# Second expert stage of a two-stage kernel: the output copied during the last expert, whose rows are written straight to the output

## The chip, the cores and the metric

One core of one Trainium2 chip runs the kernel. Times are device microseconds of one execution; a kernel's time is the median of its runs. The span of a profile goes from the first to the last instruction of one profiled execution.

## The reference

The kernel computes three residual stages on x, which is 2 x 1024 tokens of 256 floats: half of an expert layer, an attention layer, and half of an expert layer again with the same weights. The expert layer is what the change touches:

```python
x = x + 0.5 * moe(layernorm(x), Wg, w1, w2)
x = x + attention(layernorm(x))
x = x + 0.5 * moe(layernorm(x), Wg, w1, w2)
```

In `moe`, a softmax over 8 experts picks two for each token. Each expert takes at most 640 tokens (1.25 x 2048 x 2 / 8), in the order in which they chose it, computes `relu(x @ w1[e]) @ w2[e]` with 1024 hidden values, and the result is added to the token's row times the token's gate. A token that comes after the 640th of its expert gets nothing from it. So 8 x 640 = 5120 places stand for 4096 choices, and some stay empty.

## The kernel before, in words

`program` (from line 1648 on) calls `ffn` with tag "a", then the attention functions, then `ffn` with tag "b". The change is in `ffn`, and only where `out_dram` is given, which is stage b alone; names in the profile carry the stage's letter (`down_b`, `ysb_b`).

`ffn` first normalises the tokens, writes them to HBM (`normalised`), routes them, and works out for each of 8 x 5 row tiles of 128 places the token to fetch (`row_in`), the row to add to (`row_out`) and the gate (`rscale`). The `row_out` of an empty place is a spare row past the 2048 tokens. Beside that SyncE copies the residual x to an HBM tensor `accumulated` (`acc` in the code), with 640 spare rows behind it (lines 283 to 288). Then come the experts, one after the other:

- **GpSimd** gathers an expert's rows by indirect DMA into `xe`, five DMAs of 128 rows of 1 KB (`gather`, line 314), two experts ahead of their use. `add(e, r)` (lines 319 to 324) waits until tile r of expert e stands in `ysb` (`y_ok`) and issues an indirect DMA that adds its 128 rows to `accumulated` and raises `added` by 16 when it has landed. GpSimd's program is written out, expert by expert, in order.
- **TensorE** turns the gathered rows (`turn_rows`), multiplies by w1 into `up` (`up_product`) and by w2 into two PSUM banks `down[0]` and `down[1]`, used in turn (`down_tile`, lines 431 to 446). From its third tile on, `down_tile` waits until `y_ok` says that the bank has been read. The order is: up part of expert e, then the five down tiles of expert e, with the turning of the rows of expert e + 1 between them. The loop over experts is a hardware loop; the five down tiles of the last expert stand behind it.
- **ScalarE** splits the weights and the hidden values into a rounded part, and copies each down tile, times `rscale`, from PSUM into `ysb` (`copy_down`, line 530). The copies of expert e - 1 stand at the head of loop step e, those of the last expert behind the loop.
- **VectorE** makes the remainders of the split values (`rest_w2`, `rest_rows`, `rest_relu`, line 680). Behind the loop it has no work.
- **SyncE** loads each expert's weights as soon as the buffers are free (lines 294 to 298). At the end it waits for every add, copies the 2048 token rows of `accumulated` to the output in one DMA within HBM, and waits for it:

```python
            sp.wait_ge(added, 16 * ROWTILES * EXPERTS)
            if out_dram is not None:
                sp.dma_start(out_dram, acc[0:TOKENS, :]).then_inc(s_out, 16)
                sp.wait_ge(s_out, 16)
```

The order of work is that in which each engine's program is written, held together by semaphores.

Of the kernel before, what the change touches and what calls it, by code (L numbers as in the profile page):

```python
# [13 lines left out]
ALU = mybir.AluOpType  # L14
# [4 lines left out]
BATCH, SEQ, D = 2, 1024, 256  # L19
TOKENS = BATCH * SEQ  # L20
TILES = TOKENS // P
KD = D // P
EXPERTS, TOPK, DFF = 8, 2, 1024
CAP = -(-5 * TOKENS * TOPK // (4 * EXPERTS))
ROWTILES = CAP // P
# [57 lines left out]
def ffn(nc, X, x_dram, Wg, w1, w2, xn_dram, acc, consts, out_dram, norm, tag):  # L83
# [11 lines left out]
    with ExitStack() as ctx:  # L95
        def sb(name, shape, dt):
            return ctx.enter_context(nc.sbuf_tensor(f"{name}_{tag}", shape, dt))

        def ps(name, shape, dt=F32):
            return ctx.enter_context(nc.psum_tensor(f"{name}_{tag}", shape, dt))  # L100

        def sem(name):
            return ctx.enter_context(nc.semaphore(f"{name}_{tag}"))
# [55 lines left out]
        row_out = sb("row_out", [P, BLOCKS], U32)  # L159
        rscale = sb("rscale", [P, BLOCKS], F32)  # L160
# [6 lines left out]
        xe = sb("xe", [P, ROWTILES, D], F32)  # L167
# [4 lines left out]
        ysb = sb("ysb", [P, ROWTILES, D], F32)  # L172
# [4 lines left out]
        down = [ps(f"down{i}", [P, BANK]) for i in range(2)]  # L177
# [12 lines left out]
        s_passed = sem("passed")  # L190
# [17 lines left out]
        xe_in = [sem(f"xe_in{r}") for r in range(ROWTILES)]  # L208
# [4 lines left out]
        turned = sem("turned")  # L213
# [5 lines left out]
        down_ok = sem("down_ok")  # L219
        y_ok = sem("y_ok")  # L220
        added = sem("added")
        s_out = sem("s_out") if out_dram is not None else None
# [7 lines left out]
        NT = len(TURNS)  # L230
# [11 lines left out]

        NH = 2 * KF
        ACCS = 2


        PIECES = (0, 10, 20, 28, CHOICES)
# [6 lines left out]
        def wait(eng, s, value):  # L254

            if not isinstance(value, int) or value > 0:
                eng.wait_ge(s, value)
# [3 lines left out]
        @block.sync  # L261
        def _(sp):
            def load_x(g):
                sp.dma_start(X[:, g * LNT:(g + 1) * LNT, :],
                             tokens(x_dram)[:, g * LNT:(g + 1) * LNT, :]).then_inc(s_x[g], 16)

            if first:
                load_x(0)
            sp.dma_start(identf[:, :], consts["identf"]).then_inc(s_gates_in, 16)
            sp.dma_start(wg[:, :, :], Wg.rearrange("(k p) e -> p k e", p=P)).then_inc(s_gates_in, 16)  # L270
            if first:
                for g in range(1, LNG):
                    load_x(g)
            for dst, src in ((before[:, :], consts["before"]), (onesb[:, :], consts["onesb"]),
                             (iota[:, :, :], consts["iota"]), (restart[:, :], consts["restart"]),
                             (lane_iota[:, :], consts["lane_iota"]), (block_iota[:, :], consts["block_iota"]),
                             (lane[:, :], consts["lane"]), (tile_base[:, :], consts["tile_base"]),
                             (spare[:, :], consts["spare"])):
                sp.dma_start(dst, src).then_inc(s_const, 16)

            sp.dma_start(w1raw[:, :, :], w1_v[0]).then_inc(w1_in, 16)
            sp.dma_start(w2raw[:, :, :], w2_v[0]).then_inc(w2_in, 16)
            if first:
                sp.dma_start(acc[0:TOKENS, :], x_dram).then_inc(s_acc, 16)
                sp.dma_start(acc[TOKENS:TOKENS + CAP, :], x_dram[0:CAP, :]).then_inc(s_acc, 16)
            else:
                sp.dma_start(tokens(acc[0:TOKENS, :]), X[:, :, :]).then_inc(s_acc, 16)
                sp.dma_start(tokens(acc[TOKENS:TOKENS + CAP, :]), X[:, 0:ROWTILES, :]).then_inc(s_acc, 16)
            for g in range(LNG):
                sp.wait_ge(s_xn, LNT * (g + 1))  # L290
                sp.dma_start(tokens(xn_dram)[:, g * LNT:(g + 1) * LNT, :],
                             xn[:, g * LNT:(g + 1) * LNT, :]).then_inc(s_xnout, 16)
            with sp.Fori(1, EXPERTS) as e:

                sp.wait_ge(w1lo_ok, KD * e)
                sp.dma_start(w1raw[:, :, :], w1_v[e]).then_inc(w1_in, 16)
                sp.wait_ge(w2lo_ok, KF * e)
                sp.dma_start(w2raw[:, :, :], w2_v[e]).then_inc(w2_in, 16)

            sp.wait_ge(added, 16 * ROWTILES * EXPERTS)  # L300
            if out_dram is not None:
                sp.dma_start(out_dram, acc[0:TOKENS, :]).then_inc(s_out, 16)
                sp.wait_ge(s_out, 16)

        @block.gpsimd
        def _(pool):


            def gather(e):

                wait(pool, turned, NT * e)
                pool.sem_inc(s_passed, 1)
                for r in range(ROWTILES):
                    pool.indirect_dma_start(  # L314
                        out=xe[:, r, :], out_offset=None, in_=xn_dram[:, :],
                        in_offset=bass.IndirectOffsetOnAxis(ap=row_in[:, e * ROWTILES + r:e * ROWTILES + r + 1],
                                                            axis=0)).then_inc(xe_in[r], 16)

            def add(e, r):
                pool.wait_ge(y_ok, ROWTILES * e + r + 1)  # L320
                pool.sem_inc(s_passed, 1)
                pool.indirect_dma_start(  # L322
                    out=acc[:, :], out_offset=bass.IndirectOffsetOnAxis(
                        ap=row_out[:, e * ROWTILES + r:e * ROWTILES + r + 1], axis=0),
                    in_=ysb[:, r, :], in_offset=None, compute_op=ALU.add).then_inc(added, 16)


            pool.wait_ge(s_block, 1)
            for c in range(LP):
                a, b = PIECES[c], PIECES[c + 1]  # L330
                pool.tensor_tensor(facts[:, a:b, 2, :], facts[:, a:b, 0, :], tile_base[:, a:b].rearrange(  # L331
                    "p (c o) -> p c o", o=1).to_broadcast([P, b - a, BLOCKS]), ALU.mult).then_inc(bases_ok, 1)
            pool.wait_ge(s_xnout, 16 * LNG)
            pool.wait_ge(rows_ok, 1)
            gather(0)
            gather(1)
            pool.wait_ge(rows_ok, 2)
            pool.wait_ge(s_acc, 16 * ACCS)
            for e in range(EXPERTS):
                for r in range(ROWTILES):  # L340
                    if r == TAKEN and e + 2 < EXPERTS:
                        gather(e + 2)
                    add(e, r)

        @block.tensor
        def _(pe):
# [118 lines left out]
        def _(act):  # L465
# [59 lines left out]
            def copy_down(e, r):  # L525
                act.wait_ge(down_ok, ROWTILES * e + r + 1)
                at = rscale[:, e * ROWTILES + r:e * ROWTILES + r + 1] if isinstance(e, int) else \
                    rscale[:, bass.ds(e * ROWTILES + r, 1)]

                act.activation(ysb[:, r, :], down[r % 2][:, 0:D], ACT.Copy, scale=at).then_inc(y_ok, 1)  # L530
# [19 lines left out]
            with act.Fori(1, EXPERTS) as e:  # L550
# [6 lines left out]
                up_part(e)  # L557

                act.wait_ge(added, 16 * ROWTILES * e)
            for r in range(ROWTILES):  # L560
                copy_down(EXPERTS - 1, r)

        @block.vector
        def _(dve):
# [110 lines left out]
            def rest_relu(e, n):  # L675
                for i in (2 * n, 2 * n + 1):
                    c, f = divmod(i, KF)
                    dve.wait_ge(hhi_ok, NH * e + i + 1)
                    a = c * HALFCAP
                    dve.scalar_tensor_tensor(hlo[:, f, a:a + HALFCAP], up[i % 4][:, 0:HALFCAP], 0.0,  # L680
                                             hhi[:, f, a:a + HALFCAP].bitcast(F32),
                                             ALU.max, ALU.subtract).then_inc(hlo_ok, 1)
# [7 lines left out]
            def up_part(e):  # L690
                for n in range(KF):
                    rest_relu(e, n)
                    if isinstance(e, int) and e == 0 and n == LAST_TURN_AFTER // 2:
                        rest_rows(0, NT - 1, FIRST_BANKS[NT - 1])
                    rest_w2(e, n)
                    if isinstance(e, int) and e == 0 and n == WEIGHTS_AFTER // 2 + 1:
                        add_weights()
# [5 lines left out]
            with dve.Fori(1, EXPERTS) as e:  # L703
                for r in range(NT):
                    if r < KD:
                        rest_w1(e, r)
                    rest_rows(e, r)
                up_part(e)


CHUNK = 512
# [1011 lines left out]
```

## Time and profile before

| what | us |
|---|---|
| time before, median of 3 runs | 945.04 |
| lowest and highest of the 3 | 941.61, 952.16 |
| the profiled execution's own time | 951.07 |
| its span in the profile | 949.0 |
| of the profiled time outside the span (951.07 - 949.0) | 2.07 |

All starts in the rows count from the start of the span. The five engines run side by side; an instruction's idle time before it is named with what ended it. POOL is GpSimd, DVE VectorE, ACT ScalarE, PE TensorE, PEld its weight loads, SP SyncE; a q behind a name is the engine's sequencer or its DMA queue. A landing is the time from a DMA's issue to its semaphore. The span ends after the output copy has landed.

### The profile page before, as it was taken

What the parts mean: (1) busy time and instruction counts of PE and PEld (TensorE: products, weight loads), DVE (VectorE), ACT (ScalarE), POOL (GpSimd) and SP (SyncE); (2) the same over time, 40 slices, a digit from 0 to 9 for tenths busy, and PEclk for the clock granted to TensorE, in tenths of its full rate; (3) what the DMA queues carried; (4) which work ended last, traced back from release to release, by engine and by line L of the source; (5) the groups of instructions that cost most, each with busy time, mean ns of one, the idle gap of its engine ahead of it and who ended that gap; (6) DMA issues with size and microseconds to landing.
All of it is one profiled execution on the core that took longest, in us unless ns stands there. A gap on an engine that the chain in (4) does not pass through costs nothing. (4 is left out here: it accounts for less than half of the span.)

```text
span 949.0 us, 18062 instructions
## 1 busy us (share of the span) xinstructions
PE 842.7 (89%) x6604; PEld 705.1 (74%) x6604; DVE 547.8 (58%) x1295; ACT 478.8 (50%) x1062; POOL 259.3 (27%) x218
## 2 busy tenths in 40 slices
PE   6389999999993797899999999987479999999993
PEld 6389999999993675445555554367379999999993
DVE  6854455444541667868888885047854465444640
ACT  6144455444541441157787787736244455444540
POOL 0435334453312164000000000000335334553322
PEclk9999999999997695569999999896579999999997
DMA  9316453454314539502223000005415443554314
GB/s 323 130 46 142 127 118 90 99 144 126 73 17 97 162 120 247 114 1 53 53 53 103 3 3 2 1 1 184 176 50 140 127 112 86 112 138 127 78 17 116
DMA packets 61178, 92.76 MB, mean 98 GB/s; under 512 B 8376, under 2 KB 49976, under 8 KB 60152
## 3 DMA queue, kind: packets, MB, share of 16 engines
q1 hardware_dynamic: 45768, 71.12, 24.8%
q0 software_dynamic: 15360, 20.98, 13.4%
q8 instruction: 31, 0.51, 0.2%
q14 instruction: 19, 0.16, 0.1%
HBM read 68.62 MB, written 27.53 MB: 101 GB/s over the span
## 5 line engine op out<-in xcount | busy, mean ns | idle before, releaser
L1257 DVE TENSOR_REDUCE a_piecemax<-a_ring 128x1 f32<-128x512 f32 (+1 forms) x256 | 150.4, 647 | 19.2 <-PE a_ring L1228 10.0
L1478 ACT ACTIVATE a_probs<-bank 128x512 f32<-128x512 f32 (+1 forms) x256 | 128.7, 578 | 62.6 <-PE bank L1216 44.3
L1228 PE MATMUL a_ring<-kt,qt 50*128 50x512 f32 (+3 forms) x384 | 130.7, 459 | 5.9 <-DMA qt<-q_parts 5.2
L1391 PE MATMUL bank<-qt,kt 52*128 52x512 f32 (+1 forms) x256 | 104.1, 485 | 4.0 <-PEq L739 1.7
L680 DVE SCALAR_TENSOR_TENSOR hlo_a<-up_a,hhi_a 128x320 fp32r<-128x320 f32 x128 | 62.9, 491 | 75.0 <-ACT hhi_a L522 72.0
L680 DVE SCALAR_TENSOR_TENSOR hlo_b<-up_b,hhi_b 128x320 fp32r<-128x320 f32 x128 | 62.9, 491 | 74.9 <-ACT hhi_b L522 72.0
L322 POOL DMA_INDIRECT accumulated<-ysb_b,row_out_b x40 | 62.8, 1570 | 122.9 <-ACT ysb_b L530 115.4
L322 POOL DMA_INDIRECT accumulated<-ysb_a,row_out_a x40 | 62.8, 1570 | 122.9 <-ACT ysb_a L530 115.3
L445 PE MATMUL down_b<-w2hi_b,hhi_b 128*128 128x256 f32 x320 | 92.2, 288 | 0.0
L445 PE MATMUL down_a<-w2hi_a,hhi_a 128*128 128x256 f32 x320 | 92.2, 288 | 0.0
L445 PE MATMUL down_a<-w2hi_a,hlo_a 128*128 128x256 f32 x320 | 90.6, 283 | 0.0
L445 PE MATMUL down_b<-w2hi_b,hlo_b 128*128 128x256 f32 x320 | 90.6, 283 | 0.0
L445 PE MATMUL down_a<-w2lo_a,hhi_a 128*128 128x256 f32 x320 | 90.5, 283 | 0.0
L445 PE MATMUL down_b<-w2lo_b,hhi_b 128*128 128x256 f32 x320 | 90.5, 283 | 0.0
L1391 PEld LDWEIGHTS bank<-qt,kt 52*128 52x128 f32 x256 | 45.8, 196 | 56.8 <-ACT a_probs L1478 38.8
L1407 PE MATMUL bank<-a_probs,a_vg 128*32 128x512 f32 (+3 forms) x768 | 83.5, 523 | 0.2 <-ACT a_probs L1475 0.2
L422 PE MATMUL up_b<-xthi_b,w1hi_b 128*128 128x320 f32 x256 | 80.1, 313 | 1.5 <-DVE xtlo_b L672 1.5
L422 PE MATMUL up_a<-xthi_a,w1hi_a 128*128 128x320 f32 x256 | 80.1, 313 | 1.5 <-DVE xtlo_a L672 1.5
L1228 PEld LDWEIGHTS a_ring<-kt,qt 50*128 50x128 f32 x384 | 71.1, 215 | 13.1 <-DVE a_piecemax L1257 6.5
L422 PE MATMUL up_a<-xtlo_a,w1hi_a 128*128 128x320 f32 x256 | 79.7, 311 | 0.0
L422 PE MATMUL up_b<-xtlo_b,w1hi_b 128*128 128x320 f32 x256 | 79.7, 311 | 0.0
L422 PE MATMUL up_a<-xthi_a,w1lo_a 128*128 128x320 f32 x256 | 79.6, 311 | 0.0
(283 smaller groups left out, 2111.4 us busy)
## 6 DMA issues: line engine op xcount, KB each, us to landing
w1raw_a<-in_L_ffn_w SPq DMA_DIRECT2D x8, 1024.0 KB, 6.2
w2raw_a<-in_L_ffn_w SPq DMA_DIRECT2D x8, 1024.0 KB, 5.0
w1raw_b<-in_L_ffn_w SPq DMA_DIRECT2D x8, 1024.0 KB, 6.3
w2raw_b<-in_L_ffn_w SPq DMA_DIRECT2D x8, 1024.0 KB, 5.2
qt<-q_parts SPq DMA_DIRECT2D x16, 256.0 KB, 5.2
X<-in_L_attn_x SPq DMA_DIRECT2D x4, 512.0 KB, 5.6
normalised<-xn_a SPq DMA_DIRECT2D x4, 512.0 KB, 12.1
X<-accumulated SPq DMA_DIRECT2D x4, 512.0 KB, 5.8
```

Source lines behind the costliest of these rows:

```text
L322: pool.indirect_dma_start(out=acc[:, :], out_offset=bass.IndirectOffsetOnAxis(ap=row_out[:, e * ROWTILES + r:e * ROWTILES + r + 1], axis=0 ...
L422: mm = pe.matmul(o, w[:, k, f * P:(f + 1) * P], x[:, a:a + HALFCAP], start=(n == 0), stop=(n == 3 * KD - 1))
L445: mm = pe.matmul(o, h[:, f, r * P:(r + 1) * P], w[:, f, :], start=(n == 0), stop=(n == 3 * KF - 1))
L680: dve.scalar_tensor_tensor(hlo[:, f, a:a + HALFCAP], up[i % 4][:, 0:HALFCAP], 0.0, hhi[:, f, a:a + HALFCAP].bitcast(F32), ALU.max, ALU.sub ...
L1228: mm = pe.matmul(bank[:, at * w:(at + 1) * w], self.qt[lane:lane + MROWS, 2 * m + q, i * P:(i + 1) * P], self.kt[lane:lane + MROWS, m, k0: ...
L1257: dve.tensor_reduce(self.piecemax[:, par, p, i:i + 1, k0 // BANK], self.ring[use % len(self.ring)][:, 0:w], AX.X, ALU.max, negate=True).th ...
L1391: mm = pe.matmul(bank[:, 0:w], keys, qt[lane:lane + KROWS, 2 * n + p, q0:q0 + w], start=True, stop=True, skip_group_check=True)
L1407: mm = pe.matmul(oT[2 * HD * hh:2 * HD * (hh + 1), q0 - c * BANK:q0 - c * BANK + w], vg[:, n % 2, j, :], probs[r % NPROBS][:, hh, 0:w], st ...
L1478: act.activation(to[:, p, par, :], score[k % SCORES][:, 0:w], ACT.Exp).then_inc(expd, 1)
```

## The change

In stage b, with LAST = 7 for the last expert:

- SyncE waits only for the adds of experts 0 to 6, then copies `accumulated` to the output, waits for that copy, and then waits for the last expert's five DMAs, which still raise `added`.
- GpSimd runs its loop of gathers and adds for experts 0 to 6. Then it waits for their adds to land and for the last turning of rows, gathers the 5 x 128 sums that stand in `accumulated` for the last expert's rows into `xe`, waits for the output copy, and writes the five tiles of `ysb` by indirect DMAs without addition straight to the output. Rows past the 2048 tokens are out of the stated bound and are dropped.
- ScalarE's five copies of the last expert go. VectorE, behind its loop, waits for the fetched sums and for each down tile and writes `down * rscale + xe` into `ysb`.

```diff
+        LAST = EXPERTS - 1
...
-            sp.wait_ge(added, 16 * ROWTILES * EXPERTS)
-            if out_dram is not None:
+            if out_dram is None:
+                sp.wait_ge(added, 16 * ROWTILES * EXPERTS)
+            else:
+                sp.wait_ge(added, 16 * ROWTILES * LAST)
                 sp.dma_start(out_dram, acc[0:TOKENS, :]).then_inc(s_out, 16)
                 sp.wait_ge(s_out, 16)
+                sp.wait_ge(added, 16 * ROWTILES * EXPERTS)
...
+            def fetch_sums(r):
+                pool.indirect_dma_start(
+                    out=xe[:, r, :], out_offset=None, in_=acc[:, :],
+                    in_offset=bass.IndirectOffsetOnAxis(ap=row_out[:, LAST * ROWTILES + r:LAST * ROWTILES + r + 1],
+                                                        axis=0)).then_inc(xe_in[r], 16)
+            def write_rows(r):
+                pool.wait_ge(y_ok, ROWTILES * LAST + r + 1)
+                pool.sem_inc(s_passed, 1)
+                pool.indirect_dma_start(
+                    out=out_dram[:, :], out_offset=bass.IndirectOffsetOnAxis(
+                        ap=row_out[:, LAST * ROWTILES + r:LAST * ROWTILES + r + 1], axis=0),
+                    in_=ysb[:, r, :], in_offset=None, bounds_check=TOKENS - 1,
+                    oob_is_err=False).then_inc(added, 16)
...
-            for e in range(EXPERTS):
+            for e in range(EXPERTS if out_dram is None else LAST):
...
+            if out_dram is not None:
+                pool.wait_ge(added, 16 * ROWTILES * LAST)
+                pool.wait_ge(turned, NT * EXPERTS)
+                pool.sem_inc(s_passed, 1)
+                for r in range(ROWTILES):
+                    fetch_sums(r)
+                pool.wait_ge(s_out, 16)
+                for r in range(ROWTILES):
+                    write_rows(r)
...
-            for r in range(ROWTILES):
-                copy_down(EXPERTS - 1, r)
+            if out_dram is None:
+                for r in range(ROWTILES):
+                    copy_down(LAST, r)
...
+            if out_dram is not None:
+                dve.wait_ge(added, 16 * ROWTILES * LAST)
+                for r in range(ROWTILES):
+                    dve.wait_ge(xe_in[r], 16 * (EXPERTS + 1))
+                    dve.wait_ge(down_ok, ROWTILES * LAST + r + 1)
+                    dve.scalar_tensor_tensor(ysb[:, r, :], down[r % 2][:, 0:D],
+                                             rscale[:, LAST * ROWTILES + r:LAST * ROWTILES + r + 1], xe[:, r, :],
+                                             ALU.mult, ALU.add).then_inc(y_ok, 1)
```

## Rows read from the trace of the kernel before

**Rows 1.** The page's table of engines: busy time, share of the span, instructions

```profile
PE 842.7 (89%) x6604; PEld 705.1 (74%) x6604; DVE 547.8 (58%) x1295; ACT 478.8 (50%) x1062; POOL 259.3 (27%) x218
```

**Rows 2.** Chain of waits, 915 to 950 us: start, us, what

```profile
919.93 14.41 PE down_b L445 x120
...
934.36 0.48 ACT ysb_b L530
...
934.88 1.29 issue
936.17 1.78 POOLq L95
```

**Rows 3.** Timeline of the end (start, us, engine line operation)

```profile
932.73 1.57 POOL L322 DMA_INDIRECT accumulated<-ysb_b,row_out_b  x1 [1.33 <-ACT ysb_b L530]
...
936.39 1.56 POOL L322 DMA_INDIRECT accumulated<-ysb_b,row_out_b  x1 [2.09 <-issue]
940.09 0.61 SPq L302 DMA_DIRECT2D out<-accumulated  x1
```

**Rows 4.** DMA issues, 890 to 950 us: KB each, median us from issue to landing

```profile
accumulated<-ysb_b,row_out_b POOLq DMA_INDIRECT x10, 3.7
out<-accumulated SPq DMA_DIRECT2D x1, 8.5
```

**Rows 5.** Stretches of the end: engines' busy us, PEclk, DMA share, GB/s

```profile
943.00:946.00 3.00, 0.00 (x0) 0.00 (x0) 0.00 (x0) 0.00 (x0) 0.00 (x0) 0.50 0.93 350
946.00:949.00 3.00, 0.00 (x0) 0.00 (x0) 0.00 (x0) 0.00 (x0) 0.00 (x0) 0.50 0.00 0
```

**Rows 6.** Stretches of the last expert's up part, columns as in Rows 5

```profile
910.50:915.00 4.50, 4.50 (x33) 4.50 (x32) 3.32 (x8) 2.87 (x8) 0.00 (x0) 1.00 0.00 0
915.00:920.00 5.00, 5.00 (x36) 5.00 (x35) 3.90 (x9) 3.22 (x10) 0.00 (x0) 1.00 0.00 0
920.00:923.00 3.00, 3.00 (x27) 3.00 (x26) 0.87 (x3) 0.85 (x3) 0.00 (x0) 1.00 0.00 0
```

**Rows 7.** Timeline of GpSimd, 722 to 732 us, gathers and adds

```profile
727.42 0.95 POOL L314 DMA_INDIRECT xe_b<-normalised,row_in_b  x1 [0.30 <-issue]
728.67 0.95 POOL L314 DMA_INDIRECT xe_b<-normalised,row_in_b  x1 [0.30 <-issue]
729.92 1.62 POOL L322 DMA_INDIRECT accumulated<-ysb_b,row_out_b  x1 [0.30 <-issue]
```

**Rows 8.** DMA issues, 722 to 730 us

```profile
xe_b<-normalised,row_in_b POOLq DMA_INDIRECT x5, 2.8
accumulated<-ysb_b,row_out_b POOLq DMA_INDIRECT x2, 4.8
```

**Rows 9.** Timeline of GpSimd and ScalarE around the last expert's first tile

```profile
907.22 1.55 POOL L322 DMA_INDIRECT accumulated<-ysb_b,row_out_b  x1 [1.33 <-ACT ysb_b L530]
...
924.09 1.55 POOL L322 DMA_INDIRECT accumulated<-ysb_b,row_out_b  x1 [15.32 <-ACT ysb_b L530]
...
922.84 0.47 ACT L530 ACTIVATE ysb_b<-down_b,rscale_b 128x256 f32<-128x256 f32 x1 [2.15 <-PE down_b L445]
```

**Rows 10.** VectorE reading PSUM, lines 1593 and 680: duration ns min/median/max

```profile
L1593 DVE TENSOR_TENSOR X<-bank,X x16: 414/424/426, 628.4 to 645.1; 128x256 f32<-128x256 f32 x16
L680 DVE SCALAR_TENSOR_TENSOR hlo_b<-up_b,hhi_b x128: 483/492/492, 697.8 to 920.4; 128x320 fp32r<-128x320 f32 x128
```

**Rows 11.** SBUF to HBM writes by SyncE, 346 to 353 us, issue to landing

```profile
q_parts<-p_parts SPq DMA_DIRECT2D x1, 512.0 KB, 2.8
k_parts<-p_parts SPq DMA_DIRECT2D x1, 128.0 KB, 2.9
```

**Rows 12.** DMA issues of the whole run, two of them

```profile
accumulated<-X SPq DMA_DIRECT2D x1, 2048.0 KB, 14.4
...
k_parts<-p_parts SPq DMA_DIRECT2D x4, 128.0 KB, 5.0
```

**Rows 13.** GpSimd's last add of the first expert stage

```profile
294.64 1.56 POOL L322 DMA_INDIRECT accumulated<-ysb_a,row_out_a  x1 [2.12 <-issue]
```

## The prediction

> **What bounds the kernel now.** I read the table of engines first. TensorE is busy for 842.7 of the 949.0 us of the span [rows 1], but that is an average over stages, and the change leaves TensorE's work alone, so the question is what ends last. The chain of waits shows it: the last expert's 120 down matmuls run without a gap from 919.93 to 934.34, ScalarE copies the last tile from 934.36 for 0.48 us, and GpSimd issues the add [rows 2]. The timeline gives the rest: the last add starts on GpSimd at 936.39, and SyncE issues the output copy at 940.09 [rows 3]. The DMA issues give 3.7 us from an add's issue to its landing and 8.5 us for the copy [rows 4]: 936.39 + 3.7 = 940.09, and 940.09 + 8.5 = 948.6, which is 0.4 us before the end of the span. While the copy runs no engine is busy, and in its last 3 us not even a DMA is: the stretch from 946 shows a DMA share of 0.00 [rows 5]. From the last matmul to the end there are 14.7 us in a row: 0.5 copy out of PSUM, 1.55 to GpSimd's issue, 3.7 add, 8.5 output copy, 0.4 close. The end is bound by one chain, and there is room beside it earlier on: between 910.5 and 923 TensorE is full, GpSimd has nothing, and the DMA share is 0.00 [rows 6].
>
> **The output copy moves.** SyncE now waits for the adds of experts 0 to 6. The last of these is issued at 907.22 [rows 9] and lands 3.7 us later [rows 4], at 910.9. SyncE's queue holds nothing else by then but its last wait, so the copy is issued at about 911 and lands, at 8.5 us, at 919.4. The stretch is free of other transfers [rows 6], except for the five new fetches. What hides the copy is the last expert's up part and its down tiles. The cover: GpSimd waits for the copy ahead of its first write. Tile 0 leaves PSUM at 922.84 and the tiles follow at (934.36 - 922.84) / 4 = 2.88 us [rows 2, 9]. For the fifth write to start on time at 936.35, the four ahead of it must be through; at an add's 1.62 + 0.30 us apiece, the longest of the nearby rows [rows 7], the copy has to land by 936.35 - 4 x 1.92 = 928.7. That is 9.3 us of slack; past it each us late costs one. So the move is worth the whole 8.5 us. From below, a copy that lands as slowly as the 2 MB one out of SBUF, 14.4 us beside other traffic [rows 12], ends at 925.3 and still costs nothing.
>
> **Five fetches are added on GpSimd.** Queued on GpSimd behind its wait for `added` are the fetches, the wait for the copy and the writes, and nothing else. The wait ends at 910.9; the second wait, for the last turning of rows, was met earlier, as TensorE is in the up part that follows it. A gather holds GpSimd for 0.95 us with 0.30 us to the next [rows 7], so five go out in 5 x 1.25 = 6.3 us, by 917.2, and land 2.8 us after issue [rows 8], the fifth by 918.8. VectorE wants the first at 922.84. TensorE would first feel a late fetch at tile 2, which needs bank 0 read by 922.84 + 2.88 = 925.7. So the cost is nothing, with nearly 12 us of slack for the first (landed by 913.8).
>
> **VectorE takes over the copy.** Behind VectorE's new wait for `added` stand only its own five additions; three operations of 0.87 us in all are left to it after 920 [rows 6], so it is free when tile 0 is done. The trace has no multiply-and-add of 128x256 from PSUM. The nearest rows are the addition of the same size at 0.42 us and the same kind of operation at 128x320 at 0.49 us [rows 10]; ScalarE's copy took 0.48 us [rows 2]. I take 0.45: a gain of 0.03, with ends of -0.06 and +0.01 us. ScalarE's five copies go, and nobody waits for that.
>
> **The last write replaces the last add.** An add holds GpSimd for 1.55 to 1.62 us and a gather for 0.95 [rows 3, 7]; landing is 3.7 against 2.8 us [rows 4, 8]. A write of 128 rows without addition, with a bound on its row numbers, is not in the trace. Like the gather it reads and writes each row once, without reading its target; unlike it, its target is HBM. Plain writes from SBUF to HBM by SyncE landed in 2.8 us for 512 KB and 2.9 for 128 KB [rows 11], so the target alone need not cost more. I take the gather's 2.8, a gain of 0.9 us. The ends: 5.0 us, the median of all 128 KB writes to `k_parts` [rows 12], a loss of 1.3; and 2.4, if the last tile's places are mostly empty and their rows dropped, so that little is moved (an estimate: 2.8 less 128 KB at the 350 GB/s of the copy [rows 5], 0.4), a gain of 1.3.
>
> The Trainium skill (DMA: Bandwidth & Descriptors, section Anatomy of one DMA — SWDGE (gpsimd) path) speaks against pricing this write by a gather: most of a small DMA's fixed time, it says, is the wait until the target confirms the last byte, and HBM is the slowest target. By its fit of 2.0 us plus the bytes at 436 GB/s, an estimate, 128 KB would land in 2.3 us, and the span would end at 939.05. The SyncE rows bear out no extra for HBM as the target; an indirect write they don't show.
>
> **GpSimd's wake.** From the end of ScalarE's copy to the start of the last add there are 1.55 us, 1.29 of them "issue" [rows 2], while the first tile's add starts 924.09 - 923.31 = 0.78 us after its copy [rows 9]. The first stage's last add has the same long gap, 2.12 us of issue before it [rows 13], so it seems to belong to the last DMA of GpSimd's program. The last write will stand there too; I keep 1.55, with 0.78 as the other end.
>
> **The sum.** 934.34 + 0.02 + 0.45 = 934.81 for the tile, + 1.55 = 936.36, + 2.8 = 939.16, + 0.4 = 939.55 for the span, against 949.0: 9.45 us less, of which 8.5 are the copy, 0.9 the write, the rest VectorE and rounding. What is late next, once the copy is gone, is the last tile's own write, 5.2 us behind the last matmul. The profiled execution's own time was 951.07, with 2.07 us outside the span that should not change; it would become 941.6. The median of the runs is 945.04, 6 us below that execution. No term depends on what made that one slow, so I take the same 9.45 us off: 935.6.
>
> **The rivals.** *The write into HBM lands late* (chance 0.12). In the output copy 2.6 us or more lie between the last moved byte and the landing [rows 5]; if the scattered rows pay as much, the write takes up to 5.0 us and the gain is 8.5 - 1.3 = 7.2. For: an add beside other traffic landed in 4.8 [rows 8]. Against: the add into the same memory takes 3.7 in the quiet end, with more to do. Time 936.5 to 937.8.
>
> *The moved transfers get in each other's way* (0.04). The copy and the five fetches start together at 911 and both read `accumulated`. The Trainium skill (same page, section Issuing engines are not separate DMA queues) says that transfers of different queues run on the same 16 DMA engines and interleave. For: 2 MB took 14.4 us in company [rows 12]. Against: it would take 18 us to reach the 928.7 of the cover. At 21 us the copy lands at 932 and 3.3 us are given back: 938.9.
>
> *The bounded write is dear on GpSimd* (0.04). If checking the bound made GpSimd go through the rows in its own program, the five writes would run one after another instead of one per tile. The first can start at 924.1; with c us apiece and 0.30 between, the fifth ends at 924.1 + 5c + 1.2, lands 3.7 - 1.55 = 2.15 later, and the span ends 0.4 after that. It meets 949.0 at c = 4.2; from there on the change is a loss, 9 us slower at c = 6, or 954. For: no row shows such a write. Against: no indirect DMA here holds GpSimd longer than 1.62 us, and the gathers look up row numbers too.
>
> **How the numbers follow.** The forecast, a gain of 8.5 to 10.6 us (an add's landing; or a write of 2.4 with a wake of 0.78), has 0.80 (934.4 to 936.5), the rivals 0.12, 0.04 and 0.04. A measurement of this kernel can tell about 1% from no change, which is 9.45 us: the forecast lies on that bound. Dropped rows and a shorter wake lie on the far side of it, a write at an add's price on the near side, so I give 0.48 of the forecast's 0.80 to faster by over 1% and 0.32 to within 1%, to which the late write and the crowded transfers add 0.16 and the smallest loss of the dear write 0.01; slower by over 1% keeps 0.03. For the range: the lowest run shown less the largest gain is 941.61 - 10.6 = 931.0. The upper end is the smallest gain but one, 7.2, taken from a median that comes out half-way to the highest run, (945.04 + 952.16) / 2 = 948.6: 941.4.
>
> **What would show it.** Right: the output copy is issued near 911 and lands by 925; the five fetches land before 923; TensorE's matmuls still end near 934.3; after the last of them come one VectorE operation of 0.42 to 0.49 us, a gap of 0.8 to 1.6, and a write that lands in 2.4 to 3.7; the span ends 0.4 us later with no transfer behind it. Wrong: a gap between down tiles, writes back to back at the end, SyncE waiting for the copy past 928.7, or more than 3.7 us from the last write to its landing.

## The result, and the profile after

| | kernel before | changed kernel |
|---|---|---|
| median, us (20 runs each) | 946.69 | 939.38 |
| lowest, highest | 941.31, 955.78 | 935.45, 948.49 |
| span of the profiled execution | 949.0 | 943.6 |
| end of the last down matmul in it | 934.34 | 936.15 |
| from there to the end of the span | 14.66 | 7.45 |

The ratio is 0.9931 (95% interval 0.9907 to 0.9955): 6.5 us less, between 4.3 and 8.8; the two medians are 7.31 apart. The forecast of 9.45 us less lies just outside that interval. The measured median, 939.38, lies inside the range given, 931.0 to 941.4, and 3.8 above the forecast of 935.6. Ratios here and below compare fast runs alone, which leaves out three very long ones: 1328 and 1923 us of the kernel before, beside e1 to e3, and 4194 us of e3. The last row of the table is the one to work with: the matmuls of the changed profile end 1.8 us later than before because the part ahead of stage b came out longer in that execution (stage b's first load is issued at 647.84, before at 646.00), and nothing there was changed. From the last matmul on the change is worth 14.66 - 7.45 = 7.21 us.

The chain of waits of the changed kernel, 905 to 945 us (start, us, what), answers to [rows 2]:

```profile
921.74 14.41 PE down_b L476 x120
...
936.17 0.02 DVEq L746
...
936.24 0.49 DVE ysb_b L747
...
936.86 0.51 issue
937.37 1.21 POOLq L95
```

Its timeline of GpSimd, 895 to 945 us, answers to [rows 3, 9]: fetches on line 345, writes on line 354.

```profile
909.03 1.55 POOL L327 DMA_INDIRECT accumulated<-ysb_b,row_out_b  x1 [1.33 <-ACT ysb_b L561]
913.66 1.02 POOL L345 DMA_INDIRECT xe_b<-accumulated,row_out_b  x1 [3.08 <-DMA accumulated<-ysb_b,row_out_b]
...
918.91 0.94 POOL L345 DMA_INDIRECT xe_b<-accumulated,row_out_b  x1 [0.30 <-issue]
926.20 1.03 POOL L354 DMA_INDIRECT out<-ysb_b,row_out_b  x1 [6.34 <-DVE ysb_b L747]
929.00 1.01 POOL L354 DMA_INDIRECT out<-ysb_b,row_out_b  x1 [1.78 <-DVE ysb_b L747]
932.78 0.98 POOL L354 DMA_INDIRECT out<-ysb_b,row_out_b  x1 [2.77 <-issue]
934.72 0.98 POOL L354 DMA_INDIRECT out<-ysb_b,row_out_b  x1 [0.96 <-DVE ysb_b L747]
937.60 0.98 POOL L354 DMA_INDIRECT out<-ysb_b,row_out_b  x1 [1.89 <-DVE ysb_b L747]
```

Its DMA issues, 885 to 944 us, as in [rows 4]:

```profile
xe_b<-accumulated,row_out_b POOLq DMA_INDIRECT x5, 5.6
out<-ysb_b,row_out_b POOLq DMA_INDIRECT x5, 2.4
out<-accumulated SPq DMA_DIRECT2D x1, 8.7
```

VectorE starts 0.09 us after the last matmul and takes 0.49; GpSimd starts the write 0.87 us later, at 937.60; this last one of the five lands in 2.3 us, and SyncE leaves its wait for it at 940.0, 2.4 us after the start. The span ends at 943.6. What fills the 3.6 us is not in the chain, which stops at GpSimd's sequencer on line 95, the end of the block. The list of that line's instructions shows it (duration ns min/median/max, first and last start us; one of each per stage), first of the changed kernel:

```profile
L95 POOLq DRAIN  x2: 6032/6650/7269, 295.4 to 937.4; - x2
L95 SPq COMPARE_BRANCH  x2: 38/38/38, 299.3 to 940.0; - x2
L95 SPq EVENT_SEMAPHORE  x2: 17/17/17, 302.8 to 943.6; - x2
```

and of the kernel before:

```profile
L95 POOLq DRAIN  x2: 7215/7250/7286, 294.4 to 936.2; - x2
L95 SPq COMPARE_BRANCH  x2: 38/38/38, 298.4 to 948.6; - x2
L95 SPq EVENT_SEMAPHORE  x2: 17/17/17, 301.9 to 948.9; - x2
```

At the end of a block every engine runs a DRAIN and then meets the others at a barrier. GpSimd's starts with its last indirect DMA, at 936.2 before and 937.4 after, and takes 7.2 and 6.0 us: both end at 943.4. Before, SyncE left its wait for the output copy only at 948.6, and GpSimd's DRAIN had been over for 5 us. Now SyncE is through at 940.0 and has to wait. The waits of SyncE's queue, 885 to 945 us, give the name of another engine:

```profile
SPq L308 <- DMA out<-ysb_b,row_out_b: 26.4, 1, 26.4
SPq L95 <- PEq L95: 3.5, 1, 3.5
```

That is 3.5 us at the barrier, put down to TensorE's sequencer. But TensorE's own work ended at 936.15. The profile puts a wait for several engines down to the one that it sees last; where that one had long been done, it was another.

### The profile page after: what moved, and what is told of

Read it like the earlier page. It is cut to its first block and busy times, and to the rows that moved or that the text cites. A ratio compares the mean times of both kernels' runs of the same rounds, so it can differ in the third digit from the quotient of the medians.

```text
span 943.6 us, 18079 instructions
## 1 busy us (share of the span) xinstructions
PE 844.0 (89%) x6604; PEld 706.2 (75%) x6604; DVE 550.2 (58%) x1300; ACT 476.6 (51%) x1057; POOL 261.6 (28%) x223
## 5 line engine op out<-in xcount | busy, mean ns | idle before, releaser
L327 POOL DMA_INDIRECT accumulated<-ysb_b,row_out_b x35 | 55.1, 1573 | 101.5 <-ACT ysb_b L561 96.0
```

The source lines that it names most:

```text
L327: pool.indirect_dma_start(out=acc[:, :], out_offset=bass.IndirectOffsetOnAxis(ap=row_out[:, e * ROWTILES + r:e * ROWTILES + r + 1], axis=0 ...
```

## The experiments

The theory: the DRAIN behind GpSimd's last indirect DMA, hidden by the output copy before, now ends the span, and costs 3.2 of the 9.45 us. Its rivals: the late close belongs to the write or to the barrier itself; or the DRAIN costs the same wherever it stands. All stretches below go from the end of the last down matmul (its row's start in the chain plus 14.41) to the end of the span. In the two kernels that were traced twice they came out at 4.29 and 4.29, and at 4.22 and 4.23 us, while their whole spans differ by over 4 us. Each ratio is to the kernel before as it ran beside that experiment; a dash stands where only a profile was taken.

| run | last matmul ends | span | stretch | ratio to before |
|---|---|---|---|---|
| kernel before | 934.34 | 949.0 | 14.66 | 1 |
| changed kernel | 936.15 | 943.6 | 7.45 | 0.9931 (0.9907 to 0.9955) |
| e1, no DRAIN in b | 933.31 | 937.6 | 4.29 | 0.9893 (0.9857 to 0.9929) |
| e10, the same again | 928.91 | 933.2 | 4.29 | 0.9879 (0.9848 to 0.9910) |
| e2, no DRAIN in a and b | 932.98 | 937.2 | 4.22 | 0.9893 (0.9855 to 0.9930) |
| e11, the same again | 928.27 | 932.5 | 4.23 | 0.9876 (0.9844 to 0.9908) |
| e3, before, no DRAIN in b | 926.09 | 940.7 | 14.61 | 0.9995 (0.9963 to 1.0027) |
| e4, wait ahead of DRAIN | 931.03 | 939.1 | 8.07 | - |
| e5, no writes | 926.21 | 927.1 | 0.89 | - |
| e6, adds to the output | 933.87 | 943.1 | 9.23 | 0.9951 (0.9917 to 0.9985) |
| e8, e6 without DRAIN | 931.54 | 937.7 | 6.16 | - |
| e9, copy after fetches | 930.69 | 938.2 | 7.51 | - |
| e7, writes without bound | 925.39 | 932.9 | 7.51 | - |

**e1, the DRAIN left out in stage b.**

```diff
-        block = ctx.enter_context(nc.Block())
+        block = ctx.enter_context(nc.Block(no_gpsimd_drain=out_dram is not None))
```

> The changed kernel, with stage b closed without GpSimd's DRAIN (the other engines keep theirs, and the closing barrier stays). Theory (the DRAIN behind GpSimd's last indirect DMA, 6.0 us in the changed kernel, now ends the span): the stretch from the last matmul to the end falls from 7.5 to about 4.2 us, the landing of the last write plus 0.3, and the ratio to the kernel before becomes about 0.989. Rival (the 3.5 us between the last write's landing and the end are a handshake with TensorE's sequencer, which is what the waits name, or the write's own completion): the stretch stays at 7.5 us and the ratio at about 0.993.

4.29 us and 0.9893, and 0.9879 when timed again. The list of line 95 has one DRAIN of GpSimd left, that of stage a, and SyncE's wait at the barrier is gone:

```profile
L95 SPq COMPARE_BRANCH  x2: 38/38/38, 299.5 to 937.1; - x2
L95 POOLq DRAIN  x1: 7134/7134/7134, 295.6 to 295.6; - x1
```

```profile
SPq L95 <- PEq L95: 0.2, 1, 0.2
```

SyncE leaves its wait at 937.1 and the span ends at 937.6. The write lands and the barrier is met as before (with one more semaphore event per engine in the list of line 95), so the rival that blames the write or the barrier falls. The DRAIN cost 7.45 - 4.29 = 3.16 us.

**e3, the same in the kernel before.** The edit is that of e1.

> The kernel before, with stage b closed without GpSimd's DRAIN. Theory (the DRAIN ran beside the output copy, to 943.4 of 949.0): no change, ratio 1.00, and still 14.7 us from the last matmul to the end. Rival (the DRAIN costs its time wherever it stands): 3 us less, ratio about 0.997, stretch about 11.5 us.

14.61 us and 0.9995: there the DRAIN was free.

**e4, a wait ahead of the DRAIN.**

```diff
                 for r in range(ROWTILES):
                     write_rows(r)
+                pool.wait_ge(added, 16 * ROWTILES * EXPERTS)
```

> The changed kernel, where GpSimd waits for the landing of its last write before it closes, DRAIN kept. If the DRAIN only waits for transfers to land, it is short now and the end is where it is without the DRAIN or earlier than 7.5 us: 4.2 to 4.5 us from the last matmul. If it has a fixed part of about 3.4 us behind the landing, the end stays at 7.5 us. If it takes its 6 us from wherever it starts, the stretch grows to about 10 us.

```profile
L95 POOLq DRAIN  x2: 3889/5615/7341, 294.5 to 935.0; - x2
L95 SPq COMPARE_BRANCH  x2: 38/38/38, 298.5 to 934.8; - x2
```

With nothing in flight the DRAIN (the shorter of the two, at 935.0) still takes 3.89 us, and the stretch is 8.07: near the second case, 0.6 above it. So the DRAIN does not just wait for transfers to land: behind a landed write it takes 3.9 us; begun with the write, in the changed kernel, it ends 943.4 - 939.9 = 3.5 us after the landing. Nor is it always long: at three other block ends of the changed kernel, where GpSimd's block has no indirect DMA, its DRAIN ends within 0.1 us of GpSimd's last operation (2.9 us at 365.5 and 0.7 at 625.9, each begun beside one) or takes 0.04 us with none before it (626.8). What the 3.9 us are spent on stays open; e2 and e11 below show when they are paid.

**e5, no last writes.** The five `write_rows` and SyncE's wait for them go, so the output lacks the last expert's part.

> The changed kernel without its last five writes to the output: the last expert's part is left out of the output, and SyncE waits only for the copy. Theory (the write and the DRAIN behind it are all that follows VectorE's last addition): the stretch from the last matmul to the end falls from 7.5 to about 1.3 us (0.1 wake, 0.5 addition, 0.5 VectorE's own DRAIN, 0.2 barrier). Rival (something else closes late, TensorE's or SyncE's part of the barrier): it stays above 3.5 us.

0.89 us, and not 1.3: VectorE's DRAIN starts at 926.3, with the last addition, and not behind it. The write with its wake is 4.29 - 0.89 = 3.40 us, with the DRAIN 6.56; nothing else closes late. GpSimd's DRAIN is still there, from 911.7 for 6.58 us, but now hidden under the down tiles. It ends 5.3 us after the last of the fetches has landed, so 3.5 us behind the landing is no constant.

**e6, the copy part alone, and e8, e6 without the DRAIN.** `fetch_sums`, VectorE's additions and GpSimd's two waits ahead of the fetches go, ScalarE's copies come back.

```diff
                     in_=ysb[:, r, :], in_offset=None, bounds_check=TOKENS - 1,
-                    oob_is_err=False).then_inc(added, 16)
+                    oob_is_err=False, compute_op=ALU.add).then_inc(added, 16)
```

> The copy part of the change alone: the output is copied during the last expert, no sums are fetched, ScalarE copies the last tiles as before, and GpSimd adds them straight to the output with an accumulating DMA behind the copy. Theory (the gain of the change is the copy's 8.5 us less what the DRAIN now shows, and the plain write only shortens the rest): 0.5 for ScalarE, 0.8 to 1.55 to GpSimd's start, 7.0 from an add's start to the end of its DRAIN, 0.1 to close: 8.4 to 9.2 us from the last matmul, against 7.5 in the changed kernel and 14.7 before; ratio about 0.994. Rival (fetching and VectorE's addition carry the gain): 11 us or more, ratio above 0.996.

> The same as the run before with stage b closed without GpSimd's DRAIN. Theory: 0.5 + 0.8 to 1.55 + 3.7 for an add to land + 0.4 to close: 5.4 to 6.2 us from the last matmul, 1.1 to 1.9 above the 4.3 of the plain write without DRAIN. Rival (the add into the output costs more than one into the sums, as it carries a bound): above 6.5 us.

9.23 and 6.16 us, at the upper ends of both estimates, because the long wake is there, 1.6 us from ScalarE's copy to GpSimd's start. So of the 7.21 us that the change takes off the stretch, the copy alone brings 14.66 - 9.23 = 5.43, and the fetched sums with VectorE's addition 1.78: a wake of 0.87 for 1.6, and 6.0 for 7.1 us from the last DMA's start on GpSimd to the end of the span, as a write lands sooner than an add and its DRAIN is shorter (6.03 for 7.05). By the ratios alone the two kernels cannot be told apart: the intervals of 0.9951 and 0.9931 overlap.

**e9, the copy after the fetches.**

```diff
                 sp.wait_ge(added, 16 * ROWTILES * LAST)
+                for r in range(ROWTILES):
+                    sp.wait_ge(xe_in[r], 16 * (EXPERTS + 1))
                 sp.dma_start(out_dram, acc[0:TOKENS, :]).then_inc(s_out, 16)
```

> The changed kernel, where SyncE starts the output copy only once the five fetches have landed. Theory (the fetches took 4.0 to 7.0 us because they ran beside the copy, and both have room): the fetches land in about 2.8 us each, the copy is issued 9 us later and lands some 5.8 us before the last matmul ends, the first writes start late and go back to back, and the stretch from the last matmul to the end stays at 7.5 us. Rival (the slower landing belongs to the fetches themselves, rows of the sums just written): 4 us and more also without the copy beside them. If the cover is shorter than worked out, the stretch grows by 1 us or more.

DMA issues and GpSimd's writes, 905 and 895 to 960 us:

```profile
xe_b<-accumulated,row_out_b POOLq DMA_INDIRECT x5, 2.7
...
out<-accumulated SPq DMA_DIRECT2D x1, 8.1
```

```profile
925.21 1.03 POOL L356 DMA_INDIRECT out<-ysb_b,row_out_b  x1 [10.81 <-DMA out<-accumulated]
926.55 1.01 POOL L356 DMA_INDIRECT out<-ysb_b,row_out_b  x1 [0.31 <-issue]
927.87 0.98 POOL L356 DMA_INDIRECT out<-ysb_b,row_out_b  x1 [0.30 <-issue]
929.27 0.98 POOL L356 DMA_INDIRECT out<-ysb_b,row_out_b  x1 [0.41 <-issue]
932.14 0.98 POOL L356 DMA_INDIRECT out<-ysb_b,row_out_b  x1 [1.90 <-DVE ysb_b L749]
```

Without the copy beside them the fetches land in 2.7 us (median of the three whose landing the trace has), beside it in 5.6 (median of four). In the changed kernel those four, issued from 914.98 to 918.91, all land right behind the copy, which lands at 921.5: at 922.0, 922.3, 922.6 and 922.9. The copy, issued at 916.18, lands 8.1 us later, four writes go back to back at 1.3 to 1.4 us, the fifth is on time, and the stretch is 7.51. The copy ends 930.69 - 924.3 = 6.4 us ahead of the last matmul instead of 936.15 - 921.5 = 14.6, and 8 us of the cover are used up at no cost, in an order in which the fetches are through before the copy starts.

**e7, writes without a bound.** The writes go to the rows of `accumulated`, no `bounds_check`; the output lacks the last expert's part.

> The changed kernel, whose five last writes go to the rows of the sums instead of the output, without a bound, so that the rows of empty places are moved too (the last expert's part is left out of the output). Theory (the bound costs nothing on GpSimd, and dropping the empty rows saves a little of the transfer): GpSimd is held 0.95 to 1.0 us as with the bound, the last write lands in about 2.8 us instead of 2.3, and the stretch from the last matmul to the end is 7.5 to 8.0 us. Rival (the bound costs GpSimd time): held under 0.9 us.

```profile
accumulated<-ysb_b,row_out_b POOLq DMA_INDIRECT x5, 2.4
```

GpSimd is held 0.96 to 0.99 us against 0.98 to 1.03 with the bound, and the write lands in 2.4 us all the same. That rows were dropped in the changed kernel shows in the bytes: behind its last write 0.05 MB moved, here 0.13 MB. That write landed in 2.3 us, this one in 2.4. The first half of the theory holds; of the second, at most 0.1 us is left.

**e2, e10 and e11, the DRAIN of stage a as well.** `no_gpsimd_drain=True` in both stages; e10 is e1 once more.

> The same with GpSimd's DRAIN left out at the end of stage a too. Theory: the first stage ends with the same 7.2 us DRAIN, of which about 3.1 us (298.6 to 301.7) stand behind everything else, so the start of the attention stage comes about 3 us earlier, and the whole is 13 us faster than the kernel before, ratio about 0.986. Rival: no change beside the changed kernel, 0.993; or the first stage's 3 us are waited for by something else, 0.989.

> The changed kernel without GpSimd's DRAIN in stage b, timed once more beside the next run: 0.989 to the kernel before, and 4.3 us from the last matmul to the end.

> The DRAIN left out in both stages, timed once more beside the run before. If the 3.3 us by which the attention stage starts earlier reach the end, the ratio is 0.0035 below that of the run before, about 0.9858; if the attention stage gives them back, it is the same, 0.989.

The start of the attention stage moves up, from 303.00 to 299.69 in e1 and e2, from 302.62 to 299.17 in e10 and e11, but the ratios are the same in both pairs. The stretches after it, of e10 and then of e11 (us, busy us of PE, PEld, DVE, ACT, POOL with counts, granted clock, DMA share, GB/s):

```profile
310.00:320.00 10.00, 6.52 (x19) 5.21 (x20) 4.42 (x14) 3.88 (x8) 0.00 (x0) 0.50 0.89 319
320.00:330.00 10.00, 9.07 (x55) 6.92 (x54) 8.22 (x18) 4.31 (x8) 3.62 (x3) 0.95 0.31 32
```

```profile
310.00:320.00 10.00, 8.51 (x27) 5.57 (x25) 4.83 (x20) 2.28 (x5) 0.00 (x0) 0.66 0.58 201
320.00:330.00 10.00, 8.12 (x40) 7.51 (x40) 8.73 (x24) 4.04 (x9) 3.72 (x3) 0.68 0.37 36
```

From 320 to 330 the granted clock is 0.95 in e10, near the 2.4 GHz level, but 0.68 in e11, which spends part of that stretch at 1.2 GHz; in e1 and e2 it is 0.90 and 0.75. TensorE starts its work there 3.4 us earlier in e11. In stretches of 2 us, the clock of e11 is at the higher level from 318 to 322, TensorE is busy for only 0.12 us from 320 to 322, and from 324 to 330 the clock is 0.50; in e10 it rises between 320 and 322 and stays at 1.00 to 350. The lead of e11 in SyncE's issues, 3.45 us at 299, is 2.79 at 321 and 0.91 at 346. So most of the 3 us are given back early in the attention stage, and the traces differ there by the lower clock. That the clock is the cause was not isolated, and the ratios alone could not have shown the 3 us: 0.0035 is about the width of one side of each interval.

Nor is the work of the DRAIN gone with it. GpSimd's next DRAIN, at the end of the next block (line 780), takes 2.9 us in e10 and 6.9 in e2 and e11. In e10 it ends 0.1 us after GpSimd's last operation, in e2 and e11 4.0 us after it, though it starts some 60 us after the last indirect DMA has landed. So the first DRAIN behind the indirect DMAs pays some 4 us, as in e4, however long ago they landed. No engine waits for it there: the engines meet at the end of that block at 392.4 in e2 as in e10, and the lead was lost before. In e1 no DRAIN of GpSimd's follows in the span.

## Why the prediction came out as it did

- *The output copy moves*: right. It is issued at 912.83, takes 8.7 us beside the fetches (8.5 forecast), and lands 4.7 us ahead of the first write. e9 uses up 8 of the 9.3 us of slack at no cost, with the fetches ahead of the copy. For the order of the changed kernel no run shows the slack; it is likely shorter, for a reason that the next point has.
- *Five fetches*: the cost was right, nothing; the size was off, 4.0 to 7.0 us to land instead of 2.8, as they ran beside the copy and landed right behind it. The prediction gives copy and fetches each a slack of its own. The trace ties them: a copy that lands later takes the fetches with it, and VectorE's first addition, at 924.77, came 1.8 us after the last fetch had landed, and not some 9 us after the first. The section Issuing engines are not separate DMA queues of the Trainium skill (DMA: Bandwidth & Descriptors) says that DMAs started by different engines run on the same 16 DMA engines and interleave. The trace agrees in so far as the fetches are slower beside the copy, 5.6 us for 2.7 in e9.
- *VectorE*: 0.49 us for 0.45, and 0.09 instead of 0.02 us ahead of it.
- *The write*: 2.4 us for 2.8, at the low end. The reason given for that end, dropped rows, fell with e7. The fit of the Trainium skill (DMA: Bandwidth & Descriptors, section Anatomy of one DMA — SWDGE (gpsimd) path) gave an estimate of 2.3 us for 128 KB. The trace of e7, where all 128 KB move, agrees with 2.4. A write into HBM cost no more than a gather out of it, 2.4 us against 2.7 in e9.
- *GpSimd's wake*: 0.87 us instead of 1.55. That the long gap belongs to the last DMA of GpSimd's program was wrong: here the third write has it (start 932.78, behind an addition that ended at 930.96), and the adds of e6 and e8 have it at the fifth. The DRAIN does not make it: without the DRAIN the last gap is 0.87 in e1 too, and 1.6 in e8 as in e6. What does was not tried.
- *The sum, "+ 0.4 for the span"*: this step failed. The close was read from an end in which SyncE came last by 5 us, and was carried over as a constant; it is 3.6 us, GpSimd's DRAIN with 0.2 behind it. The list of line 95 of the kernel before has the DRAIN, ending at 943.4, 9.1 us after the last matmul; the prediction names the last tile's write as what is late next, and not this. In order, the write counted until SyncE leaves its wait: 0.09 + 0.49 + 0.87 + 2.4 + 3.6 = 7.45 against 0.02 + 0.45 + 1.55 + 2.8 + 0.4 = 5.2. The four terms ahead of it were together 0.97 us too long, the close 3.2 too short. Without the DRAIN the stretch is 4.29, and the gain from the last matmul on would have been 10.4, inside the 8.5 to 10.6 that the prediction gives 0.80; with it the 7.2 is outside.
- *The rivals*: none of the three came at a price; of the second, the fetches were crowded, at no cost. The late end is a fourth, a wait behind the one removed, on an engine whose last instruction had been covered by the very copy that was moved. That the gain of 7.2 us equals the 7.2 of the first rival, a write that lands in 5.0, is chance: the write landed in 2.3.

The time fell to the near side of the 1% bound for that reason: 7.2 us in the profiles, 6.5 by the ratio. That it still lies inside the range is in part luck: the range's upper end was set by the first rival's gain and by room for the scatter of the median, and not by a late close.

## What to carry to other kernels

When the last transfer of a kernel is moved away, list every engine's last instruction, the sequencers' own included, with its end: the second-latest is the new end, and here it was 3.4 us behind the landing that the forecast stopped at. In this kernel a block whose last GpSimd work is an indirect DMA pays for a DRAIN unless something later hides it (e3, e5); where SyncE waits for all those transfers anyway, leaving it out of the last block (e1, e10) gave a kernel faster than both, 0.988 to 0.989 of the time before. Time saved ahead of a stage need not reach the end (e2, e11): compare the starts and the granted clock of the stretches behind it.

## What the runs showed of the hardware

- GpSimd's DRAIN at a block's end took 6.0 to 7.3 us when it began with an indirect DMA still in flight, 3.9 us with all of them landed (e4), and 0.04 us in a block without work of GpSimd's. Left out, it made GpSimd's next one 4.0 us longer, some 60 us later (e2, e11). The same instruction took 0.4 to 0.5 us on VectorE and ScalarE at the ends of the two expert stages.
- A scattered write of 128 rows of 1 KB from SBUF to HBM held GpSimd for 1.0 us and landed in 2.3 to 2.7, with or without a bound on its rows; an accumulating one held it for 1.55 and landed, with nothing beside it, in a median of 3.7 to 3.8, into the sums as into the output.
- Gathers issued behind an output copy of 2 MB landed only after it, in 5.6 instead of 2.7 us. The copy was itself hardly slower: 8.4 to 8.7 us beside them, 8.1 to 8.5 without.
